# Attention with the causal mask added on TensorE, maxima units moved ahead of the last scores, and two normalizations on Pool

### What is the reference?

```python
x = x + 0.5 * ffn(layernorm(x))
x = x + attn(layernorm(x))      # 32 batches, 256 tokens, 16 heads of 8
x = x + 0.5 * ffn(layernorm(x))

def attn(x):
    q, k, v = (heads(x @ W.T + b) for W, b in ((Wq, bq), (Wk, bk), (Wv, bv)))
    scores = einsum('bqhd,bkhd->bhqk', q, k) * attn_scale
    scores = where(chunk_mask(T, 64), -inf, scores)
    return einsum('bhqk,bkhd->bqhd', softmax(scores), v) @ Wo.T + bo
```

### What does the change do?

- A constant `mask_kq` of four causal triangles (0 or -1e30, bf16) is made. In each score unit one product of the identity with it opens the PSUM accumulation, and the score products add to it. Pool's `mask_probs` goes, and `weigh_values` waits for the exponentials themselves.
- The first units of the maxima two batches ahead, three in place of two, are issued between the units 1 and 2 of the last score group; VectorE's order around them follows.
- `norm_ahead` and `centre_x2` move from ScalarE to Pool (the centring's sign changes, and with it the router's copy).
- ScalarE takes the first exponentials ahead of the copy of `PV` and of the value evacuation.

```diff
 # Pool
+            def key_mask():
+                step(g.memset(mask_kq[:, :, :], 0.0))
+                step(g.affine_select(out=mask_kq[:, :, :], in_=mask_kq[:, :, :], compare_op=ALU.is_ge, fill=BIG, base=0,
+                                     pattern=[[0, 4], [1, P]], channel_multiplier=-1))
...
-            def mask_probs(b, g4):
-
-                pool.wait_ge(st_free, 12 * b + 3 * g4 + 2)
-                heads = slice(4 * (g4 % 2), 4 * (g4 % 2) + 4)
-                for k, some in ((2, prob1[:, heads, P:SEQ]), (3, prob0[:, heads, :])):
-                    pool.wait_ge(st_free, 12 * b + 3 * g4 + k)
-                    g.affine_select(out=some, in_=some, compare_op=ALU.is_ge, fill=0.0, base=0,
-                                    pattern=[[0, 4], [1, P]], channel_multiplier=-1).then_inc(pr_masked, 1)
+            def norm_ahead(n, some):
+                pool.wait_ge(ln1_scales, 1)
+                pool.wait_ge(a_full, use_xnT(n - 1) + 1)
+                for k in some:
+                    t = 4 * n + k
+                    g.tensor_scalar(xn[:, 0, k, :], tile(rows, t, 0, C), rows[:, t, MEAN:MEAN + 1],
+                                    ln1_rstd[:, t:t + 1], ALU.subtract, ALU.mult).then_inc(ln1_tiles, 1)
+
+            def centre_x2(b):
+                pool.wait_ge(x2_step, X2_STEPS * (b - 1) + 3)
+                if b >= 2:
+                    pool.wait_ge(b_full, use_b(b, 2) + 1)
+                for k in range(2):
+                    g.tensor_scalar(xn2[:, k, :], tile(rows, 2 * (b - 1) + k, 0, C), mv2[:, k, 0:1], None,
+                                    ALU.subtract).then_inc(xn2_done, 1)
...
                     if has["parts"]:
                         split_rest(k_part, n + 2, 3, k_split)
-                    if has["main"]:
-                        mask_probs(b, 1)
+                    if has["prev2"]:
+                        centre_x2(b - 1)
                     if has["a"]:
                         split_q_first(n + 2, 64 * (i + 1 + r), 1 - r)
-                    if has["main"]:
-                        mask_probs(b, 2)
+                    if has["norm"]:
+                        norm_ahead(n + 3, range(0, 2))
...
 # ScalarE
+                    if has["main"]:
+                        exps(b, 0, (0,))
                     if has["prev"]:
                         act.wait_ge(pv_done, 4 * b)
                         s_.copy(pv_s[:, :, :], PV[:, :].rearrange("p (a q) -> p a q", a=2)).then_inc(pv_out, 1)
+                    if has["main"]:
+                        exps(b, 0, (1,))
                     if has["v"]:
                         evac_v(n)
                     if has["main"]:
-                        exps(b, 0)
+                        exps(b, 0, (2,))
...
-                    if has["prev2"]:
-                        centre_x2(b - 1)
...
-                    if has["norm"]:
-                        norm_ahead(n + 3)
...
 # VectorE
+                    if ahead:
+                        maxima(b + 1, range(0, 2))
+                    if has["prev2"]:
+                        residual(b - 1, n - 1 + u, 1 - u)
+                    if ahead:
+                        maxima(b + 1, (2,))
...
 # TensorE
                 if k < 2:
+                    both = dst[:, :].rearrange("p (h q) -> p h q", h=2)
+                    t_.matmul(both[:, :, P:SEQ], identb[:, :], mask_kq[:, 0:2, :], start=True, stop=False,
+                              skip_group_check=True)
                     for j in range(2):
                         h = 4 * g + 2 * k + j
-                        ins = t_.matmul(dst[:, j * SEQ:(j + 1) * SEQ], k_stack[r][0:KROWS, u, h, P:SEQ],
-                                        q_stack[r][0:KROWS, u, h, :], start=True, stop=True)
+                        ins = t_.matmul(both[:, j, :], k_stack[r][0:KROWS, u, h, P:SEQ],
+                                        q_stack[r][0:KROWS, u, h, :], start=False, stop=(j == 1),
+                                        skip_group_check=True)
                 else:
+                    t_.matmul(dst[:, :], identb[:, :], mask_kq[:, :, :].rearrange("p h q -> p (h q)"), start=True,
+                              stop=False, skip_group_check=True)
...
-                pe.wait_ge(pr_masked, 8 * b + 2 * g + 2)
+                pe.wait_ge(st_free, 12 * b + 3 * g + 3)
...
-                    maxima_ahead((2,))
...
+                            if g == 3 and k == 1 and b + 2 < BATCH:
+                                pe.wait_ge(stack_in[1 - r][u], 64 * (i + 1 + r))
+                                for unit in range(3):
+                                    unit_max(b + 2, 0, unit, 1 - r, u)
...
-                            if not known(b) or b + 2 < BATCH:
-
-                                pe.wait_ge(stack_in[1 - r][u], 64 * (i + 1 + r))
-                                for unit in range(2):
-                                    unit_max(b + 2, 0, unit, 1 - r, u)
```

More of the change, by code:

```diff
@@ L77, in macaron @@
         mask_qk = sb("mask_qk", [P, 2 * P])
+        mask_kq = sb("mask_kq", [P, 4, P], BF16)
         group_no = sb("group_no", [P, NT, GROUPS])
@@ L127, in macaron @@
         ln1_rstd = sb("ln1_rstd", [P, NT])
-        ln1_shift = sb("ln1_shift", [P, NT])
         norm_space = sb("norm_space", [P, 2 * 1024])
@@ L221, in macaron @@
         ln1_scales = sem("ln1_scales")
+        ln1_tiles = sem("ln1_tiles")
         bo_added = sem("bo_added")
@@ L237, in macaron @@
         st_free = sem("probs_ready")
-        pr_masked = sem("probs_masked")
         pv_done = sem("pv_done")
@@ L575, in router @@
                     if i == 2:
+                        key_mask()
+                    if i == 3:
                         fill_sources(2 * i + 2)
@@ L623, in add_bias @@
             def add_bias(n):
-                pool.wait_ge(ln1_done, n + 1)
+                if n < 3:
+                    pool.wait_ge(ln1_done, n + 1)
+                else:
+                    pool.wait_ge(ln1_tiles, 4 * (n - 2))
                 g.tensor_tensor(tiles(rows, 4 * n, 4)[:, :, 0:C], tiles(rows, 4 * n, 4)[:, :, 0:C],
@@ L668, in iteration @@
                     b, n, u, r, has = stages(i, v)
-                    if has["main"]:
-                        mask_probs(b, 0)
                     if has["a"]:
@@ L674, in iteration @@
                         split_rest(k_part, n + 2, 3, k_split)
-                    if has["main"]:
-                        mask_probs(b, 1)
+                    if has["prev2"]:
+                        centre_x2(b - 1)
                     if has["a"]:
                         split_q_first(n + 2, 64 * (i + 1 + r), 1 - r)
-                    if has["main"]:
-                        mask_probs(b, 2)
+                    if has["norm"]:
+                        norm_ahead(n + 3, range(0, 2))
                     if has["a"]:
                         split_rest(q_part, n + 2, 0, q_split)
-                    if has["main"]:
-                        mask_probs(b, 3)
                     if has["a"]:
                         split_k_first(n + 2)
+                    if has["norm"]:
+                        norm_ahead(n + 3, range(2, 4))
                 attention_loop(pool, iteration)
@@ L803, in evac_negmax @@
                 s_.copy(negmaxT[:, :], BA[0:2 * HEADS, 0:P].bitcast(BF16)).then_inc(a_free, 1)
[L805 to L821, removed]
             def round_up():
@@ L893, in iteration @@
                         act.wait_ge(b_full, use_b(b, 3) + 1)
-                        s_.mul(tiles(logits, 2 * (b - 2), 2).rearrange("p t c -> p (t c)"),
-                               BB[:, 0:2 * NLOG], -1.0).then_inc(b_free, 1)
+                        s_.copy(tiles(logits, 2 * (b - 2), 2).rearrange("p t c -> p (t c)"),
+                                BB[:, 0:2 * NLOG]).then_inc(b_free, 1)
                     if has["main"]:
@@ L1214, in x2_aggr @@
                 wait_apart(dve, x2_step, X2_STEPS * (b - 1) + 2)
-                wait(dve, xn2_done, b - 1)
+                wait(dve, xn2_done, 2 * (b - 1))
                 for k in range(2):
@@ L1241, in attention @@
                 rsqrt(rows[:, 8:NT, RSTD], ln1_rstd[:, 8:NT], NT - 8)
-                v_.scalar_tensor_tensor(ln1_shift[:, :], rows[:, :, MEAN], -1.0, ln1_rstd[:, :], ALU.mult,
-                                        ALU.mult).then_inc(ln1_scales, 1)
+                dve.sem_inc(ln1_scales, 1)
                 norm_pair(2)
@@ L1250, in iteration @@
                     ahead = has["main"] and has["nxt"]
[L1252 to L1257, removed]
-                    if ahead:
-                        maxima(b + 1, range(4, 6))
+                    if ahead:
+                        maxima(b + 1, range(0, 2))
[3 more added lines that the diff above has]
+                        maxima(b + 1, (2,))
+                    if has["prev2"]:
+                        x2_stats(b - 1)
+                    if ahead:
+                        maxima(b + 1, (3,))
+                    if has["prev2"]:
```

(19 more changed lines are left out.)

### What does the profiler show before the change?

The page is one execution under the profiler, slowest core; times in us unless marked ns, Lnnn a source line. Parts: engine busy times, 40 slices in busy tenths (PEclk is TensorE's granted clock), DMA queues, the critical chain, the costliest instruction groups (busy, mean ns, idle before and its releaser), DMA issues.

```text
span 1115.9 us, 25861 instructions
## 1 busy us (share of the span) xinstructions
PE 924.4 (83%) x7836; PEld 693.1 (62%) x7836; DVE 789.7 (71%) x3880; ACT 556.5 (50%) x1348; POOL 601.4 (54%) x746
## 2 busy tenths in 40 slices
PE   7736999999936888888988888888884389999996
PEld 7724888888713565555656655555552278888884
DVE  5595666666656788887888888888875855556553
ACT  5432333333312667776777777667663333333332
POOL 4045667666422556664655565656331566666662
PEclk9999999999955999999999999999997589999998
DMA  9074111111084334444343333344300611111110
GB/s 276 1 156 107 43 43 46 45 42 45 26 206 131 96 99 110 116 115 102 101 108 106 100 105 97 95 115 105 99 3 1 158 44 43 40 43 46 43 40 15
DMA packets 77995, 92.40 MB, mean 83 GB/s; under 512 B 9412, under 2 KB 68492, under 8 KB 72616
## 3 DMA queue, kind: packets, MB, share of 16 engines
q1 hardware_dynamic: 69160, 73.62, 25.3%
q0 software_dynamic: 8704, 17.13, 5.5%
HBM read 58.88 MB, written 30.22 MB: 80 GB/s over the span
## 4 chain that ended last, share of the span: by engine, by line
PE 55%; DVE 28%; DMA 6%; ACT 5%; issue 4%; SPq 1%; POOL 0%; POOLq 0%; ACTq 0%; DVEq 0%
DVE bank L1170 14%; PE bank L1393 11%; PE bank L1347 6%; PE bank L1349 6%; PE bank L1348 5%; PE bank L1358 5%; DVE maxs L1170 3%; PE bank L1479 3%; DMA q_stack<-negmaxT 3%; PE bank L1417 3%; DVE k_stack L1051 3%; PE bank L1298 2%; ACT prob L854 2%; PE bank L1442 1%; PE bank L1342 1%
## 5 line engine op out<-in xcount | busy, mean ns | idle before, releaser
L1170 DVE CUSTOM_DVE_ANT_0 bank<-bank,mask_qk 128x256 f32<-128x256 f32 (+1 forms) x1024 | 331.1, 390 | 83.6 <-PE bank L1442 60.7
L655 POOL TENSOR_SCALAR_AFFINE_SELECT prob<-prob 128x512 f32<-128x512 f32 x256 | 158.1, 635 | 201.6 <-ACT prob L854 200.7
L854 ACT ACTIVATE prob<-bank 128x512 f32<-128x512 f32 x384 | 218.4, 601 | 51.5 <-PE bank L1458 48.0
L1136 DVE SCALAR_TENSOR_TENSOR ffn_space<-ffn_space,prob,bank 128x256 f32<-128x256 f32 x272 | 118.6, 478 | 146.0 <-ACT ffn_space L763 143.9
L759 ACT COPY ffn_space<-bank 128x256 f32<-128x256 f32 x272 | 88.0, 376 | 251.6 <-PE bank L1358 251.6
L599 POOL DMA_INDIRECT prob<-token_rows,ids x136 | 140.0, 1029 | 48.0 <-issue 44.3
L1393 PE MATMUL bank<-down_s,ffn_space 128*128 x1088 | 154.0, 285 | 1.3 <-ACT ffn_space L759 1.3
L1393 PEld LDWEIGHTS bank<-down_s,ffn_space 128*128 128x128 f32 x1088 | 132.1, 191 | 24.8 <-issue 23.2
L1170 DVE DVE_READ_ACCUMULATOR2_ANT maxs<- 128x1 f32 x1024 | 144.1, 141 | 0.0
L1458 PE MATMUL bank<-q_stack,k_stack 98*128 98x256 bf16 x512 | 100.4, 279 | 17.0 <-DMA q_stack<-negmaxT 16.7
L1442 PE MATMUL bank<-k_stack,q_stack 96*128 96x256 bf16 x512 | 97.7, 284 | 13.9 <-DMA k_stack<-qk_parts 8.8
(11 more groups left out here) (179 smaller groups left out, 1841.1 us busy)
## 6 DMA issues: line engine op xcount, KB each, us to landing
q_stack<-qk_parts SPq DMA_DIRECT2D x32, 576.0 KB
k_stack<-qk_parts SPq DMA_DIRECT2D x96, 192.0 KB
qk_parts<-ffn_space SPq DMA_DIRECT2D x64, 192.0 KB, 2.3
token_rows<-rows SPq DMA_DIRECT2D x16, 528.0 KB, 8.1
rows<-x SPq DMA_DIRECT2D x8, 520.0 KB, 7.2
rows<-in_x SPq DMA_DIRECT2D x8, 512.0 KB, 7.2
prob<-token_rows,ids POOLq DMA_INDIRECT x136, 2.6
x<-norm_space,ids POOLq DMA_INDIRECT x68, 2.3
```

The source lines that it names most:

```text
L655: g.affine_select(out=some, in_=some, compare_op=ALU.is_ge, fill=0.0, base=0, pattern=[[0, 4], [1, P]], channel_multiplier=-1).then_inc(pr ...
L854: s_.activation(dst, src[:, :], ACT.Exp).then_inc(st_free, 1)
L1136: ins = v_.scalar_tensor_tensor(hid[:, w, h], silu[:, w, h], slot_rows[:, u, W0 + e:W0 + e + 1], UP[w][:, h], ALU.mult, ALU.mult)
L1170: ins = v_.tensor_tensor_reduce(src[:, j * keys:(j + 1) * keys], src[:, j * keys:(j + 1) * keys], mask_qk[:, 0:keys], 1.0, LEAST, ALU.add, ...
```

### What were the times without the change?

| what | value |
|---|---|
| median time | 1120.02 us |
| profiled execution, its span | 1117.72 us, 1115.9 us |
| busy, whole span | PE 83%, DVE 71%, ACT 50%, POOL 54% |
| busy of 600 to 700 us (attention) | PE 88.49, DVE 84.75, ACT 73.57, POOL 57.63 us, granted clock 1.00 |
| chain that ended last, by engine | PE 55%, DVE 28%, DMA 6%, ACT 5%, issue 4% |

### What was predicted before the run?

The prediction took no single engine to bound attention, with waits passing between VectorE, TensorE and ScalarE. Its terms, 0.9 - 0.5 - 1.1 = -0.7 us a batch, times 32, gave -22 us: 1098 us, range 1072 to 1124.

### Faster or slower?

Run time went up by 0.51%.

The changed kernel took 1124.20 us (median of 8 runs, 1122.15 to 1126.94) against 1116.49 us of the kernel before (8 runs): ratio 1.0051, 95% interval 1.0033 to 1.0068. It is slower by half a per cent, and 1098 us was forecast. The ratios in this text are taken over the fast runs and are not quotients of the medians, which lie 7.7 us apart here where the ratio gives 5.7 us.

The account below looks back on a forecast made before the run.

Parts of the forecast that it names:

- Pool's selections: Attention, eight a batch of 634 ns on Pool: their removal worth nothing itself, value products waited only 2.0 us in 380 us.
- step 1: Turn of a batch: three maxima units ahead of the last scores return half of VectorE's 2.3 us wait, 1.1 us a batch.
- step 2: Attention: ScalarE loses centring and normalization; of TensorE's 1.4 us a batch wait for exponentials, 0.5 us comes back.
- this risk: Attention: the later value evacuation may hold up the transposes after the first scores; allowed for within the 0.5 us credit.
- step 3: Attention, TensorE: twelve added mask products take 1.76 us a batch, of which half, 0.9 us, lies on the path.
- the other two terms: The gains of step 1 and step 2 in attention: 1.1 us and 0.5 us a batch.
- Pool's new work: Normalization and centring moved to Pool: claimed short and needed late, given no cost.
- strongest rival: Attention: TensorE becomes the bound, all 1.76 us count against 1.1 us, 21 us added, 1141 us; slower had chance 0.22.

### Why was the prediction wrong?

**The main cause.** The mask products on TensorE cost what the whole change lost, and of the gains that were to pay for them only ScalarE's relief came, to be spent again by ScalarE's new order (the first exponentials ahead of the copy of `PV` and of the value evacuation). Built up step by step, each by its ratio to the kernel before run beside it: mask products in place of Pool's selections 1.0055; with the normalizations on Pool 1.0015; with the three maxima units in front too 1.0014; with ScalarE's new order, which is the full change, 1.0051. At 1117 us that is +6.1, -4.5, -0.1 and +4.1 us, 5.7 us in all; by the intervals of the ratios, an estimate, each of these steps is known to about 3 us. Without the mask products, and with all the rest of the change, the ratio was 0.9985 (0.9967 to 1.0003). The loss lies in attention: in the two profiled executions TensorE began the first value projection at 353.1 us before and 352.9 us after, and the last at 817.9 and 823.5 us.

**Failed step 1: "half" of VectorE's wait, 1.1 us a batch or 35 us, returns with the three units.** VectorE reduces twelve units of score products a batch to row maxima, units 0 to 11, and the change moved units 0 to 2 forward in TensorE's order, ahead of the last scores of the running batch. With these units moved alone the kernel took 1114.6 us, ratio 0.9995 (0.9983 to 1.0006): nothing that can be measured came back. VectorE waited 56.8 us for units from 420 to 800 us before and 56.0 us with the units moved. The prediction saw that unit 3, the first that was not moved, still stands behind the negated maxima and the first scores, and yet counted half. Before the change too, unit 2 stood ahead of that point in TensorE's order, so the amount of work that VectorE has before unit 3 is the same; it only comes earlier, and at the turn that the timeline shows the 1.15 us that it waited for unit 2 became 1.18 us for unit 3. What sets the end of that wait is the start of the next batch's scores, and no part of the change moves that forward. The wait for unit 0, the longest of all, fell only from 33.6 to 26.6 us, and that too was waited for again at later units.

**Failed step 2: ScalarE's relief, 0.5 us a batch or 16 us, net of the later value evacuation.** The relief exists, but smaller: the normalizations on Pool, added to the mask products alone, moved the ratio from 1.0055 to 1.0015, 4.5 us or 0.14 us a batch, and the wait of TensorE's matmuls for exponentials, 7.4 us in 380 us with the mask products alone, disappeared. The 34.4 us in 380 us that the prediction started from are idle time of the weight loads (PEld); the matmuls of the same source line waited 13.1 us in the kernel before, 0.5 us a batch, so that the credit took nearly all of it:

```profile
PE bank L1463 <- ACT prob L854: 13.1, 24, 0.8
```

The later evacuation took the relief away again: with ScalarE's old order put back into the changed kernel it took 1119.3 us, ratio 1.0014, against 1.0051. The changed kernel has TensorE's transposes waiting 0.90 us in every second batch on the evacuated values, since the evacuation now follows two exponentials and a copy. The prediction named this risk and set it off inside a positive term; net, the term was about zero.

**Mis-sized step 3: half of the masks' 1.76 us a batch on the path, 28 us in 32 batches.** Their length was right: 0.11 us with 256 columns, 0.23 us with 512. The Trainium skill (TensorE: Matmul & The Clock Gate, section on the back-to-back issue gap) gives 262 cycles as the gap of a product of 256 columns by itself at the upper clock, by estimate 109 ns at 2.4 GHz; the trace agrees with 0.11 us at a granted clock of 1.00. Only 6.4 us showed with the masks alone, about 0.2 us a batch, a ninth of their length. Most of the rest fell into TensorE's waits: of 380 us it idled 48.6 us without masks and 23.4 us with them, about 1 us a batch. With each mask product issued twice the kernel took 26 us more and left TensorE 9.1 us idle: the cheap gaps had been used up.

**Luck in the sum.** This third error went the other way. The masks were priced some 22 us too high, and that hid nearly half of the 51 us that the other two terms had promised and that did not come; the forecast of -22 us would have been further off with the masks priced right.

**How headroom was read.** The mask products also added less to TensorE's busy time than they stream: 918.4 us without them and 960.3 us with them, 1.3 us a batch for 1.76 us. A likely reason, argued from the timeline and not tested, is that a busy time includes drain that an added product can overlap: two 256-column score products are recorded as 0.38 us although the next unit starts 0.22 us after them. The Trainium skill (Perfetto Trace Analysis, section on identifying the most-contended engine) says that TensorE's matmul busy share is a poor measure of how near it is to its limit, because pipelined instructions look smaller in the trace. The trace agrees: 1.76 us of added products show as 1.3 us of busy time.

**What held.** Pool's selections were nearly off the path: TensorE's weight loads waited 2.0 us for them in 380 us; no run removed them alone. Pool's new work delays nothing in the steady part: no wait of TensorE on Pool stands in the changed trace from 420 to 800 us. The prediction's strongest rival, TensorE as the bound with all masks paid (1141 us), was not what made the kernel slower either; TensorE comes near that state only with each mask product issued twice, when it holds 77% of the chain that ended last.

What stays open is the exact size of ScalarE's order: the intervals of 1.0014 (0.9992 to 1.0035) and 1.0051 (1.0033 to 1.0068) still touch.

### What carries over to other kernels?

Where a consumer's work is moved earlier in the producer's order, look at the first piece that was not moved: if it still stands behind the same point, the wait can go there and keep its size (56.8 against 56.0 us here). Price an added instruction by the idle time that it can fill before the bound changes, and test it with a second dose: the first set of mask products cost 6 to 8 us and the second 26. Putting one piece of an engine's work in front of another, as the exponentials ahead of the value evacuation, can take from the one what it gives to the other: here the new order cost some 4 us.

### What did the runs show of the hardware?

- A Pool instruction on a 128x128 tile with per-partition scalars was hardly cheaper, or dearer, than a selection on four times the elements: 601 ns with one scalar and 790 ns with two, where the selection over 128x512 took 634 ns. ScalarE did the same tiles in 390 and 483 ns by their mean in the trace before.
- A product of the identity with a mask, put ahead of products that accumulate on it in PSUM, took up a step of 0.11 us with 256 and 0.23 us with 512 columns before the next product, at a granted clock of 1.00.
